# Norm weight and bias behind the transposes, and the first clip's next stage begun in the second clip's last attention unit

### What does this kernel compute?

```python
def cross_attn(xcat):                                  # _L0_tok_ref, heads = 8
    xn = (xcat - mu) * rsqrt(var + 1e-5) * ln_g + ln_b
    x1, x2 = split(xn, 2, axis=0)
    q, k, v = x1 @ Wq.T + bq, x2 @ Wk.T + bk, x2 @ Wv.T + bv
    attn = softmax(einsum('bhid,bhjd->bhij', q, k) * 64 ** -0.5)
    return einsum('bhij,bhjd->bhid', attn, v) @ Wo.T + bo
x_origin, x_emap, x_lbp = split(x, 3, axis=1)          # 512 tokens each
h = cross_attn(origin, emap) + cross_attn(origin, lbp)
h = h + _L0_attn_ref(layernorm(h), ...)                # sparse: tanh(alpha * x) * w + b, then a projection ...
h = h + _L0_ffn_ref(layernorm(h), ...)                 # ffn0
h = h + _L1_attn_ref(layernorm(h), ...)                # l1: softmax without the own token
h = h + _L1_ffn_ref(layernorm(h), gamma, beta, ...)    # ffn1: weight and bias, gate, top 2 of 8 experts
...
```

### What was edited?

In `tok` the normed tokens are turned without weight and bias. Two products with the identity put weight and bias into a column over the features (`gain_t`), and the copies out of the turned bank apply them. GpSimd's passes over the second clip go; ScalarE writes the scaled tokens twice itself, and alone copies that clip's turned bank, now one bank wide. That clip's pieces begin at step 5 and not 7, and VectorE splits queries and keys one step later. Values and own scores take one bank and one row half. In `tok` and in `l1`, the first clip's output projection, addition and next stage (`sparse`, `ffn1`) up to the turned tokens go into the last steps of the schedule (`next_stage`); the second clip follows after it. The counts of `keep_on` change.

```diff
-        LATER_STEP = {"tok": 7, "l1": 0}
+        LATER_STEP = {"tok": 5, "l1": 0}
+        LEAD = {"tok": "sparse", "l1": "ffn1"}
+        TO_TOKENS_TURNED = {"sparse": 6, "ffn1": 3}
+        TO_FEATURES = {"sparse": 3, "ffn1": 2}
+        def advanced(steps, times):
+            for _ in range(times):
+                next(steps)
+            return steps
...
         def run_schedule(st, do):
...
+                k -= 1
+                if "q" in do and 0 <= k < len(LATER[st]) and LATER[st][k][0] == "qk":
+                    do["q"](lanes[1], LATER[st][k][1])
...
+                if "n" in do:
+                    do["n"](step - 4 * units)
-        BEFORE_TURN = {("sparse", 0): 33, ("ffn0", 0): 10, ("l1", 0): 14, ("ffn1", 0): 22, ("l2", 0): 14, ("l2", 1): 2,
+        BEFORE_TURN = {("sparse", 1): 24, ("ffn0", 0): 10, ("l1", 0): 14, ("ffn1", 1): 16, ("l2", 0): 14, ("l2", 1): 2,
...
         @block.tensor
...
+            ps = pair.take_one(pe, "gain")
+            for c, name in enumerate(("t_g", "t_b")):
+                for j in range(2):
+                    mm = pe.matmul(ps[64 * j:64 * j + 64, c:c + 1], W(name), W("ident")[:, 0:1], start=True, stop=True)
+            mm.then_inc(*pair.fill("gain"))
...
             def values(st, L, src, w, cols):
+                if st in ATT:
+                    ps = pair.take_one(pe, st, L.n, "v", src)
+                    for t in range(NT):
+                        mm = tokens_by(pe, ps[:, 64 * t:64 * t + 64], L.xt[src], t, SW(w))
...
             def attention(st):
...
+                def next_stage(j):
+                    if j in (-1, 0):
+                        next(first_out, None)
+                    elif j == 5:
+                        begun.append(advanced(stage_steps(LEAD[st], lanes[0]), 1))
...
+                for _ in out_heads(st, lanes[1], OUT_WEIGHTS[st]):
+                    pass
+                begun.append(advanced(stage_steps(LEAD[st], lanes[1]), 1))
...
         @block.scalar
...
-                    i = act.activation(L.x[:, t, :], L.x[:, t, :], ACT.Identity, bias=L.stat[:, 1, t:t + 1], scale=L.stat[:, 3, t:t + 1])
-                i.then_inc(*x_scaled.inc(L.n))
+                    i = act.activation(L.ahead[:, t, :, :], L.x[:, t, :].unsqueeze(1).broadcast_to([P, 2, 64]), ACT.Identity,
+                                       bias=L.stat[:, 1, t:t + 1], scale=L.stat[:, 3, t:t + 1])
+                i.then_inc(*x_turnable.inc(L.n))
...
             set_up()
+            act.wait_ge(*pair.filled("gain"))
+            finish(act, copy(gain_t[:, :], pair.view_one("gain")[:, 0:2]), pair, "gain")
             fill_strips()
...
+                if st == "tok":
+                    ps, cols = (pair.view(st, L.n, "turn", src), 256) if L.n == 0 else (pair.view_one(st, L.n, "turn", src), 512)
+                    act.activation(L.xt[src][:, 0:cols], ps[:, 0:cols], ACT.Identity, bias=gain_t[:, 1:2], scale=gain_t[:, 0:1])\
+                        .then_inc(*pair.free(st, L.n, "turn", src))
+                    return
...
             def attention(st):
...
+                def next_stage(j):
+                    if j == -1:
+                        head_rows(st, lanes[0])
+                    elif j == 3:
+                        begun.append(advanced(stage_steps(LEAD[st], lanes[0]), TO_FEATURES[LEAD[st]] - 1))
+                    elif j == 5:
+                        next(begun[0])
...
         @block.gpsimd
...
-            def layernorm_affine(L):
-                x = L.x
-                pool.wait_ge(*x_scaled.at(L.n))
-                finish(pool, pool.tensor_tensor(x, x, W("t_g").unsqueeze(1).broadcast_to([P, 12, 64]), ALU.mult), p_step)
-                finish(pool, pool.tensor_tensor(L.ahead, x.unsqueeze(2).broadcast_to([P, 12, 2, 64]),
-                                                W("t_b").unsqueeze(1).unsqueeze(1).broadcast_to([P, 12, 2, 64]), ALU.add), x_turnable, L.n)
...
         @block.vector
...
             def values8(st, L, src, s, bias):
...
-                for t in range(NT):
-                    o, i = L.v[:, src, t, :, 0:8], ps[:, strip_cols(t, 64)].rearrange("p (h d) -> p h d", h=8)
-                    ins = dve.tensor_tensor(o, i, W(bias).rearrange("p (h d) -> p h d", h=8), ALU.add) if bias else dve.tensor_copy(o, i)
+                    ins = dve.tensor_tensor(o, ps, by_head, ALU.add)
...
             def attention(st):
...
+                def attended(L):
+                    rows_add(st, L, st == "tok", t_bo2[:, :] if st == "tok" else W("l1_bo"))
+                    begun.append(advanced(one_run(stages, L), 1))
+                def next_stage(j):
+                    if j == 1:
+                        attended(lanes[0])
+                    elif j == 2:
+                        next(begun[0])
+                    elif j == 3 and st == "tok":
+                        set_up_late()
+                    elif j == 4:
+                        advanced(begun[0], to - 3)
+                    elif j == 5:
+                        next(begun[0])
...
+                attended(lanes[1])
+                advanced(begun[1], to - 1)
...
             def tok(L):
...
-                    step(dve.tensor_tensor(x, x, bcast(stat[:, 3, a:b], [P, T, 64]), ALU.mult))
-                    step(dve.tensor_tensor(x, x, bcast(W("t_g"), [P, T, 64], 1), ALU.mult))
                     dve.tensor_tensor(L.ahead[:, a:b], x.unsqueeze(2).broadcast_to([P, T, 2, 64]),
-                                      W("t_b").unsqueeze(1).unsqueeze(1).broadcast_to([P, T, 2, 64]), ALU.add).then_inc(*x_ready.inc(n, k))
+                                      stat[:, 3, a:b].unsqueeze(2).unsqueeze(3).broadcast_to([P, T, 2, 64]), ALU.mult).then_inc(*x_ready.inc(n, k))
```

More of the change, by code:

```diff
@@ L429, in audio_tower @@
         strip_b = sb("strip_b", [P, 2])
+        gain_t = sb("gain_t", [P, 2])
         strip_bq = sb("strip_bq", [P, 1])
@@ L453, in audio_tower @@
         sums_ready = signal("sums_ready")
-        x_scaled = signal("x_scaled")
         x_turnable = signal("x_turnable")
@@ L627, in _ @@
             pe.wait_ge(early, 16)
+            ps = pair.take_one(pe, "gain")
[3 more added lines that the diff above has]
+            mm.then_inc(*pair.fill("gain"))
             def turn_features(st, L, src):
                 n = L.n
+                if st == "tok" and n == 1:
+                    ps = pair.take_one(pe, st, n, "turn", src)
+                    pe.wait_ge(*x_turnable.at(n))
+                    for t in range(NT):
+                        mm = pe.transpose(ps[:, P * t:P * t + P], L.ahead[:, src * NT + t, :, :].rearrange("p a d -> p (a d)"), W("ident"))
+                    mm.then_inc(*pair.fill(st, n, "turn", src))
+                    return
                 ps = pair.take(pe, st, n, "turn", src)
@@ L637, in turn_features @@
                 if st == "tok":
-                    pe.wait_ge(*(x_ready.at(n, src // 2) if n == 0 else x_turnable.at(n)))
+                    pe.wait_ge(*x_ready.at(n, src // 2))
                 else:
@@ L675, in values @@
             def values(st, L, src, w, cols):
+                if st in ATT:
+                    ps = pair.take_one(pe, st, L.n, "v", src)
+                    for t in range(NT):
+                        mm = tokens_by(pe, ps[:, 64 * t:64 * t + 64], L.xt[src], t, SW(w))
+                    mm.then_inc(*pair.fill(st, L.n, "v", src))
+                    return
                 ps = pair.take(pe, st, L.n, "v", src)
@@ L683, in own_scores @@
             def own_scores(st, L):
-                ps = pair.take(pe, st, L.n, "own")
+                ps = pair.take_one(pe, st, L.n, "own")
                 for j, w in enumerate(("l1_q", "l1_k")):
                     for t in range(NT):
-                        mm = tokens_by(pe, ps[:, 512 * j + 64 * t:512 * j + 64 * t + 64], L.xt[0], t, SW(w), j)
+                        mm = tokens_by(pe, ps[:, 256 * j + 64 * t:256 * j + 64 * t + 64], L.xt[0], t, SW(w))
                 mm.then_inc(*pair.fill(st, L.n, "own"))
@@ L803, in attention @@
                     keep_on(heads_t, BEFORE_SCORES[st])
+                first_out = out_heads(st, lanes[0], OUT_WEIGHTS[st])
+                def next_stage(j):
[3 more added lines that the diff above has]
+                        begun.append(advanced(stage_steps(LEAD[st], lanes[0]), 1))
                 run_schedule(st, dict(h=lambda L, what: piece(st, L, what), p=double_kernel, m=scores, t=turn_maxima, e=shifted,
-                                      w=weigh, s=turn_outputs))
+                                      w=weigh, s=turn_outputs, n=next_stage))
+                for _ in out_heads(st, lanes[1], OUT_WEIGHTS[st]):
+                    pass
+                begun.append(advanced(stage_steps(LEAD[st], lanes[1]), 1))
             def causal_attention():
@@ L1243, in ffn3, with stage_steps @@
                 return ffn_relu("ffn3", L, "f3_g", 16, "f3_w1", "f3_w2", sel3)
+            OUT_WEIGHTS = {"tok": "t_wo", "l1": "l1_wo", "causal": "c_wo"}
```

(79 more changed lines are left out.)

### What does the profiler show before the change?

The page is one execution under the profiler, slowest core; times in us unless marked ns, Lnnn a source line. Parts: engine busy times, 40 slices in busy tenths (PEclk is TensorE's granted clock), DMA queues, the critical chain, the costliest instruction groups (busy, mean ns, idle before and its releaser), DMA issues.

```text
span 617.9 us, 8627 instructions; the slowest of 8 cores (606.8 to 617.9 us)
## 1 busy us (share of the span) xinstructions
PE 527.4 (85%) x3024; PEld 216.8 (35%) x3024; DVE 431.6 (70%) x1190; ACT 278.5 (45%) x636; POOL 69.1 (11%) x71
## 2 busy tenths in 40 slices
PE   7869889998888898889899789986768889887994
PEld 3422222222444444235222152323546422344321
DVE  7798688994686966258999275645545788558556
ACT  2746568678304142422266717151356343262640
POOL 5160000000133031022000010202000100101001
PEclk9868788999899998788799998979698999996998
DMA  7630478730000000006200000000000000000000
GB/s 214 164 93 1 109 193 95 101 74 1 2 1 0 2 1 2 0 1 153 53 1 1 1 2 0 2 0 0 1 2 2 1 1 0 2 0 2 1 1 17
DMA packets 21686, 19.97 MB, mean 32 GB/s; under 512 B 8811, under 2 KB 20843, under 8 KB 21259
## 3 DMA queue, kind: packets, MB, share of 16 engines
q1 hardware_dynamic: 21643, 19.42, 14.4%
HBM read 12.90 MB, written 6.51 MB: 31 GB/s over the span
## 4 chain that ended last, share of the span: by engine, by line
PE 47%; DVE 31%; ACT 11%; issue 5%; POOL 1%; DVEq 0%; ACTq 0%; POOLq 0%
DVE neg_t L2047 11%; PE pair L503 8%; PE heads_bank L786 4%; PE pair L623 3%; ACT prob_t L1361 3%; PE pair L517 3%; PE heads_bank L1108 2%; ACT prob_t L1415 2%; PE heads_bank L1230 2%; PE pair L1018 2%; PE heads_bank L1112 2%; PE heads_bank L1135 2%; PE pair L755 2%; PE pair L774 2%; PE pair L973 1%
## 5 line engine op out<-in xcount | busy, mean ns | idle before, releaser
L2047 DVE TENSOR_REDUCE neg_t<-pair 128x1 f32<-128x512 f32 x167 | 105.9, 683 | 8.3 <-PE pair L755 7.1
L1361 ACT ACTIVATE prob_t<-pair 128x512 f32<-128x512 f32 x161 | 88.9, 607 | 44.4 <-PE pair L774 43.4
L1678 POOL TENSOR_TENSOR stat<-stat,minus_half 128x4 f32<-128x4 f32 (+1 forms) x24 | 27.4, 1142 | 490.9 <-DVE stat L1971 416.8
L623 PE MATMUL pair<-zeros_t 128*128 128x512 bf16 x324 | 76.2, 386 | 1.0 <-DVE rows L2132 0.7
L503 PE MATMUL pair<-xt,w_parts 64*128 64x512 f32 (+2 forms) x204 | 61.6, 715 | 5.7 <-DVE arena L2562 2.9
L2203 DVE TENSOR_TENSOR arena<-arena,pair 128x1024 f32<-128x1024 f32 (+1 forms) x38 | 44.5, 1190 | 25.8 <-PE pair L1018 24.7
L774 PE MATMUL pair<-q_t,arena 64*128 64x512 bf16 x161 | 53.9, 412 | 5.6 <-DVE neg_t L2047 2.9
L786 PE MATMUL heads_bank<-prob_t,arena 128*9 128x512 f32 x384 | 54.7, 644 | 3.7 <-ACT prob_t L1361 3.7
L755 PE MATMUL pair<-arena 64*128 64x512 bf16 x140 | 47.4, 426 | 2.3 <-ACT prob_t L1361 1.8
L623 PEld LDWEIGHTS pair<-zeros_t 128*128 128x128 bf16 x324 | 30.3, 99 | 37.8 <-issue 4.4
L1260 ACT ACTIVATE xt<-pair 128x256 f32<-128x256 f32 x20 | 7.7, 384 | 78.5 <-PE pair L649 78.5
(11 more groups left out here) (396 smaller groups left out, 910.6 us busy)
## 6 DMA issues: line engine op xcount, KB each, us to landing
arena<-spread_rows SPq DMA_DIRECT2D x20, 192.0 KB, 3.8
skew<-kern SPq DMA_DIRECT2D x1, 2264.0 KB, 26.4
w_parts<-in_split SPq DMA_DIRECT2D x2, 1024.0 KB, 8.0
whole<-in_whole SPq DMA_DIRECT2D x1, 1866.5 KB, 10.3
spread_rows<-ahead SPq DMA_DIRECT2D x14, 128.0 KB, 2.6
scan_t<-skew SPq DMA_DIRECT2D x1, 1224.0 KB, 8.3
spread_rows<-ahead SPq DMA_DIRECT2D x6, 192.0 KB, 2.8
w_parts<-in_split SPq DMA_DIRECT2D x1, 960.0 KB, 10.6
```

Of the source, the lines that this page charges most:

```text
L623: pe.matmul(bank[:, 0:512], zeros_t[:, 0:P], zeros_t[:, :], start=True, stop=True)
L1361: act.activation(pb, pair.view_one(st, i, "e", jt, h), ACT.Exp).then_inc(*pair.free(st, i, "e", jt, h))
L1678: finish(pool, pool.tensor_tensor(L.stat[:, 3, a:b], L.stat[:, 2, a:b], minus_half[:, a:b], ALU.pow), rstd_ready, st, L.n, tag)
L2047: dve.tensor_reduce(neg_t[:, b, it, h:h + 1], ps, AX.X, ALU.max, negate=True).then_inc(*pair.free(st, i, "m", it, h))
```

### What were the times without the change?

| stretch, us | TensorE busy | VectorE busy | ScalarE busy | GpSimd busy | granted clock |
|---|---|---|---|---|---|
| 10 to 17, the first clip turned | 5.56 | 5.38 | 1.28 | 4.00 | 1.00 |
| 26 to 42, the first unit's maxima | 11.14 | 15.86 | 7.91 | 8.94 | 0.62 |
| 54 to 78, the second clip's pieces | 21.06 | 18.04 | 14.80 | 0.00 | 0.86 |
| 105 to 145, late units of `tok` | 38.27 | 38.01 | 29.02 | 0.00 | 1.00 |
| 152 to 162, end of `tok` | 6.84 | 2.38 | 5.68 | 0.00 | 1.00 |
| 162 to 172, into `sparse` | 10.00 | 7.85 | 1.02 | 2.11 | 0.83 |
| 350 to 358, end of `l1` | 4.92 | 0.85 | 4.63 | 0.00 | 1.00 |
| 358 to 367, into `ffn1` | 7.02 | 7.98 | 0.38 | 2.10 | 1.00 |

### Faster or slower?

Run time went down by 2.3%.

The kernel after takes 604.38 us (604.32 to 604.70, four runs) against 618.65 us (617.98 to 619.52, four runs): ratio 0.977, 95% interval 0.9753 to 0.9786, 14.3 us less. The forecast of 606.5 us, 601 to 612, holds the time. Its terms do not all hold: the attention units gave more than forecast, the overlap of stages less.

A forecast was written before the change was run, and what follows sets the result against it. The prediction took VectorE and the hand-over between engines, in turn, to bound the kernel. Its terms, 5.7 - 1 + 3 + 0.5 + 3 + 3 - 1.5, summed to about 12.7 us, giving 606.5 us, range 601 to 612.

The forecast's parts named there:

- GpSimd's passes: First attention, first unit's split: removing the weight and bias passes over the second clip returns 5.7 us.
- the attention units: First attention: 5.7 us from removed GpSimd work, up to 1 us taken back, and 3 us while second-clip pieces are made.
- the overlap of stages: Ends of the first and third stages' attentions: with the first clip already turned, 3 us less at each.
- the fill of the key tiles: First attention: GpSimd's fill moves forward and may take back up to 1 us.
- The second clip's pieces: First attention, early units: a split not waiting for ScalarE, three copies off VectorE and merged value additions give 3 us.
- ScalarE's extra work and the changed value products: Extra copies, tanh between the last exponentials and value products no longer alternating row halves cost about 1.5 us.
- The start: Before the first unit: two multiplications go but the strips wait for the gain column; only 0.5 us gained.
- The feared stall of the in-order engines: Both attentions, last unit: a late first-clip request stalls exponentials and products, TensorE's clock falls; 623 us, slower 0.02.

### Why the prediction came out right, and which of its steps did not

**The main cause of the 14.3 us is the first attention's units, not the overlap of stages.** With the first clip's next stage alone taken out of the last units again, the kernel after took 607.09 us, 12.2 us under the 619.31 us of before on the same chip. Two edits carry most of it. With GpSimd's two weight and bias passes alone taken out (and weight and bias left out with them), the kernel before took 614.73 us (4.6 us less); with VectorE's splits of the second clip's queries and keys alone moved one step behind ScalarE's copies, 616.28 us (3.0 us less); with both, 609.69 us (9.6 us less). The last 2.6 us of the 12.2 belong to the other edits in the units, which were not taken apart.

**GpSimd's passes: right.** The prediction said that VectorE's small steps beside these passes would fall to their usual length, 5.7 us less, with up to 1 us taken back by the fill of the key tiles that moves forward. The first cast, the subtraction and the second cast went from 1.83 + 3.44 + 0.99 us to 0.21 + 0.19 + 0.69 us, which is 5.17 us; the 0.69 is the fill's share. In the kernel before each step ended with an instruction of GpSimd: the cast at 37.42 and the first pass at 37.35, the subtraction at 40.89 and the second pass at 40.84, the second cast at 41.91 and the first fill (from 40.91, 0.95 us) at 41.86. The Trainium skill's page "SBUF — State Buffer", section "Who interferes with whom", has a lock there and no sharing: casts that run in a mode with two ports contend with GpSimd, and steps with two inputs in SBUF contend with a GpSimd instruction that reads SBUF, not with one that only writes it. These traces agree: in the kernel after the subtraction took 0.19 us at 35.08 during the fills, which only write, and the cast at 35.30 waited until they ended at 35.93. The cast at 34.84 took 0.21 us, as it met the gap between two fills (34.91 to 34.97).

On the two cores profiled not all of it reached the second unit, whose cast came 4.5 us sooner and not 5.9: the core after took 14.98 us from the first to the second cast at a granted clock of 0.78, where another (core 0) took 13.99 at 0.92. Between the medians of eight cores that stretch is 5.1 us shorter, close to the forecast 4.7. A part goes to the new order on ScalarE. With the second clip's first tile turned at step 5, ScalarE copies it (0.78 us) and only then loads the exponential's table (1.28 us), on the chain at 39.59; before, the load ran at 35.70 while ScalarE had nothing to do. Beginning at step 7 again left the kernel at 604.65 us, so the start at step 5 costs here what it gives later.

**The second clip's pieces: right in direction, the size was missed on the slowest cores.** The prediction read VectorE's waits of 1.76 and 1.03 us for ScalarE and some copies, and gave 3 us. From the second to the fifth cast the two slowest cores of before took 52.6 us and the six others 48.3 to 50.0; after the change all eight take 46.2 to 46.3. So 6.3 us are gained on the slowest and 3.7 between the medians. A wait was priced by its own length, but it does more. VectorE takes its program in order, so the maxima behind a waiting split come late, and TensorE waits for them. In the kernel before it was busy 0.51 of the 2 us from 64 to 66, with a wait of 1.30 us for the maxima, and from 68 us its granted clock was 0.50, the lower of its two levels. Over the whole unit, from the second to the third cast, the clock was 0.83 before (19.9 us) and 1.00 after (18.6 us), and 0.99 (17.3 us) with the later split alone. With the split put back into the kernel after, the same unit took 21.9 us at 0.85 on one core and 26.2 us at 0.61 on another, and the kernel 612.63 us, 8.2 us more than after. That is dearer than the 3.0 us which the edit gives alone. A wait for ScalarE's copies is longer there (2.40 us), and the slowest of eight cores sets the time; how much each of these costs was not measured by itself.

**The overlap of stages: the ends shrank nearly as said, its cost was the step that failed.** The prediction gave 3 us for each of the two ends and charged 1.5 us for ScalarE's extra work and the changed value products in both attentions together. The ends shrank by 2.57 and 2.45 us, though 0.8 us of the first came without the overlap too (13.49 us, where before took 14.30). But the last units grew by 2.25 us in the first attention and by 1.04 in `l1`.

What the charge left out is TensorE's part. The first clip's output projection stands 0.92 us long among the second clip's weightings, in both attentions; in `l1` that is nearly all. In the first attention the tanh adds 0.39 us between the last exponentials. The rest came with the granted clock. On the profiled core it was 0.75 from 145.0 to 149.5 us and had been 1.00 before: the last weighting took 1.66 us where it took 1.09, and the first clip's turning, 1.05 us, stood ahead of the second clip's. On cores 1, 2 and 5 of the same execution the clock there stayed at 1.00, the weighting took 1.09 us, the turning was done while ScalarE made its last copy, and the unit grew by 1.31 us, which is 0.92 + 0.39. Behind it, on the profiled core, the zero products of `keep_on` kept TensorE until 160.95 us, 1.1 us after VectorE had the tokens ready (159.88); on core 1 they ended first. From the eighth cast to the first projection of `sparse` it is 27.9 us without the overlap; with it five cores took 28.4 us and three took 26.5. Why the clock fell on five cores and not on three stays open.

At the end of `l1` it took 25.4 us with the overlap and 26.9 without. By the traces the overlap is worth about 1 us on the slowest core, by the times 2.7 us with intervals that overlap, and not the forecast 4.5.

**The start: about right** (0.75 us for 0.5; 1.0 between the medians of eight cores), though which core is profiled moves this by as much. The feared stall of the in-order engines with a lower clock behind it, 623 us, came only as the 2.25 us of the last unit. That the forecast total was so near is in part luck, as two errors offset each other: all but the overlap was worth 12.2 us for a forecast 8.2, and the overlap 1 to 2.7 us for a forecast 4.5.

### What carries over to other kernels?

A small VectorE step that takes ten times its usual length, and ends when a GpSimd instruction ends, is a stall that moves or goes with GpSimd's work: look for the same line elsewhere in the trace. An instruction that may wait for another engine belongs one step later in an in-order program, where there is other work before it, and its price is the wait plus what TensorE's clock loses over the unit. Filling the idle time of a tail pays only where the filler can't stand ahead of the tail's own last steps; count it on the chain, for every engine that takes part, and not in the busy share.

### What did the runs show that was not expected?

Eight cores with one program do not lose the same from one wait: with the split put back the same 127 products took 21.7 to 22.1 us on six cores and 26.1 to 26.2 us on two, while after the change the unit took 18.57 us on all eight. From the second to the fifth cast the wait cost 2.0 us on the six and 6.1 on the two, and the slowest core is the time. The kernel before had such a spread too, 48.3 to 52.6 us over that stretch, and a part of the gain is that it closed.
